# Query-row transposes at the end of every other slot, scatters that wait for the slot's progress, and two quantiser steps moved by one slot

### Which function is being tuned?

```python
x = x + L0_attn(layernorm(x))         # linear attention with decay: state*exp(w) + k*v, 16 heads of 8
x = x + L0_xattn(layernorm(x), ctx)   # 16 heads of 64, 128 context keys and 128 memory keys
x = x + L0_ffn(layernorm(x))          # top 2 of 8 experts, 128 -> 512 -> 128, gelu
x = x + L1_attn(layernorm(x))         # causal, 16 heads of 8, layernorm on each head's q and k
x = x + L1_xattn(layernorm(x), ctx)   # q is x, k and v are ctx, masked where |i - j| > 64
x = x + L1_ffn(layernorm(x))          # FP4 fake-quant of x in blocks of 32, then x_q @ w_q.T + bias
# both attentions of the second layer: softmax(q @ k.T) @ v, then an output projection
```

### What does the change do?

Three edits. The transposes of an even unit's query rows (odd slots) go from before the slot's bank 7 work to the end of the slot; those of an odd unit stay. Each scatter waits for semaphores: up to slot 128 for the normalisation of the slot's attention unit (L1103), and for group 6 at the end of the phase for later steps. The quantiser's second step goes from slot 20 of its group to 19 and its last from 23 to 22 (a group begins at a multiple of 8). The arithmetic stays the same.

```diff
-         "quant0": 18, "quant1": 20, "quant2": 21, "quant3": 23, "ft_bias": 19, "ft": 24, "fmm": 25, "sum": 25, "store": 26}
+         "quant0": 18, "quant1": 19, "quant2": 21, "quant3": 22, "ft_bias": 19, "ft": 24, "fmm": 25, "sum": 25, "store": 26}
...
                             at = GS * g + b
+                            if s <= UNITS:
+                                pool.wait_ge(S["b_nd"], s)
+                            elif g == GROUPS - 2:
+                                if k // 2 == 1:
+                                    pool.wait_ge(S["b_ot"], UNITS - 1)
+                                elif k // 2 == 2:
+                                    pool.wait_ge(S["b_ot"], UNITS)
+                                elif k // 2 == 3:
+                                    pool.wait_ge(S["b_add"], 2 * UNITS // 4 - 2)
                             pool.wait_ge(S["c_pos"], g + 1 + (halved and k // 4))
                             pool.indirect_dma_start(xs, bass.IndirectOffsetOnAxis(slot_in[:, h, at:at + 1], 0),
                                                     rows_of(g, b), None).then_inc(S["c_sc"], 16)
...
+                def query_rows(u):
+                    if 0 <= u < UNITS_H:
+                        local, g, b, r = unit(u)
+                        pe.wait_ge(S["h_max"], 2 * pass_of(u) + 2)
+                        src = xnE if local else qS[:, g % 2]
+                        for t in range(2):
+                            a = 2 * r + t
+                            m = nc.tensor.transpose(qm_bank[:, t * T:(t + 1) * T],
+                                                    src[:, b, 4 * a:4 * a + 4, :].rearrange("p j r -> p (j r)"), ident[:, :])
+                        m.then_inc(S["h_t"], 1)
...
-                    u = s - 1
-                    if 0 <= u < UNITS_H:
-                        local, g, b, r = unit(u)
-                        pe.wait_ge(S["h_max"], 2 * pass_of(u) + 2)
...
-                        m.then_inc(S["h_t"], 1)
+                    if (s - 1) % 2:
+                        query_rows(s - 1)
 
                     g = self_at(s, "qp")
...
                         m.then_inc(S["h7"], 1)
+
+                    if (s - 1) % 2 == 0:
+                        query_rows(s - 1)
```

### What did one profiled run look like?

One profiled execution on the slowest core, in us unless ns is written; L12 is line 12 of the kernel. 1 busy time (PEld: TensorE's weight loads), 2 busy tenths in 40 slices (PEclk: granted clock), 3 DMA queues, 4 the chain that ended last, 5 costly groups with the idle time before them and its releaser, 6 DMA issues.

```text
span 1504.1 us, 42925 instructions
## 1 busy us (share of the span) xinstructions
PE 1315.7 (87%) x15465; PEld 967.3 (64%) x15465; DVE 1148.1 (76%) x2779; ACT 1091.2 (73%) x2900; POOL 597.2 (40%) x679
## 2 busy tenths in 40 slices
PE   4348999999999999899873999888989999999995
PEld 1125666667676766666663999856667776777763
DVE  6999889999999988786555344367688788787765
ACT  2128998999899998899881666657767776867763
POOL 0012424343534433401004544346655665535552
PEclk9999999999999999999996999989999999999997
DMA  6933142423322242020112332230101010000000
GB/s 153 246 97 73 39 92 51 113 57 79 78 66 64 58 103 54 15 79 7 45 31 62 92 95 70 60 122 17 29 14 39 10 39 10 24 24 3 24 10 15
DMA packets 82316, 88.62 MB, mean 59 GB/s; under 512 B 15296, under 2 KB 71488, under 8 KB 77504
## 3 DMA queue, kind: packets, MB, share of 16 engines
q1 hardware_dynamic: 78016, 77.49, 19.7%
q0 software_dynamic: 4096, 8.40, 2.0%
HBM read 64.89 MB, written 17.83 MB: 55 GB/s over the span
## 4 chain that ended last, share of the span: by engine, by line
PE 54%; DVE 27%; issue 8%; ACT 7%; DMA 1%; another core or an unknown queue 1%; POOL 0%; SPq 0%; DVEq 0%; ACTq 0%; POOLq 0%
PE P L1989 6%; PE P L902 5%; PE P L746 5%; PE P L1485 4%; PE P L1518 4%; DVE xnE L2314 3%; DVE qS L2314 3%; PE P L763 3%; PE P L884 3%; PE P L2007 3%; DVE nm L1126 3%; ACT pr L954 2%; PE P L856 2%; PE P L872 2%; PE P L861 2%
## 5 line engine op out<-in xcount | busy, mean ns | idle before, releaser
L954 ACT ACTIVATE pr<-P,nm 128x256 f32<-128x256 f32 x512 | 239.0, 502 | 9.9 <-DVE nm L1126 9.8
L1126 DVE TENSOR_REDUCE nm<-P 128x4 f32<-128x1024 f32 x128 | 156.2, 1220 | 26.3 <-PE P L746 23.6
L2198 ACT ACTIVATE et<-P 128x1024 f32<-128x1024 f32 x128 | 131.1, 1024 | 60.0 <-PE P L1996 59.7
L352 POOL TENSOR_TENSOR rstd<-ve,mhalf 128x1 f32<-128x1 f32 (+2 forms) x81 | 75.4, 934 | 224.7 <-DVE ve L347 224.1
L938 ACT COPY ptS<-P 128x512 f32<-128x512 f32 x256 | 137.9, 598 | 16.8 <-remote 11.5
L746 PE MATMUL P<-kt_w,qt 64*128 64x256 f32 x1024 | 145.3, 402 | 4.5 <-ACT pr L954 4.4
L929 ACT ACTIVATE pr<-pr,ri 128x256 f32<-128x256 f32 x256 | 120.1, 533 | 28.9 <-DVE pr L1103 27.7
L1577 ACT ACTIVATE hT<-P,mixing 128x128 f32<-128x128 f32 x284 | 81.2, 367 | 66.8 <-PE P L1485 57.0
L667 POOL TENSOR_TENSOR kv_qk<-kv_qk,r_w 128x512 f32<-128x512 f32 x48 | 61.0, 1271 | 149.4 <-DVE pr L1103 102.6
L954 ACT ACTIVATION_READ_ACCUMULATOR pr<-P,nm 128x1 f32 x512 | 119.8, 234 | 0.0
L673 POOL TENSOR_TENSOR kv_qk<-kv_qk,mixing 128x512 f32<-128x512 f32 x48 | 61.0, 1271 | 145.8 <-DVE pr L1103 145.8
(11 more groups left out here) (354 smaller groups left out, 3824.6 us busy)
## 6 DMA issues: line engine op xcount, KB each, us to landing
kv_qk<-scr_v SPq DMA_DIRECT2D x16, 1024.0 KB, 8.1
r_w<-scr_r SPq DMA_DIRECT2D x16, 1024.0 KB, 10.9
xt<-scr_xs SPq DMA_DIRECT2D x71, 64.0 KB
scr_ys<-yt SPq DMA_DIRECT2D x71, 64.0 KB
x<-in_x SPq DMA_DIRECT2D x8, 256.0 KB, 9.7
scr_v<-mixing SPq DMA_DIRECT2D x8, 256.0 KB, 2.0
scr_r<-mixing SPq DMA_DIRECT2D x8, 256.0 KB, 2.0
xb<-in_x SPq DMA_DIRECT2D x8, 256.0 KB, 2.9
```

The lines of the kernel that those rows point to most:

```text
L954: e = nc.scalar.activation(pr[:, s % 3, h * KEYS:(h + 1) * KEYS], scores(s)[:, h // 2, (h % 2) * KEYS:(h % 2 + 1) * KEYS], ACT.Exp, bias=n ...
L1126: nc.vector.tensor_reduce(nm[:, s % 3, 0:4].rearrange("p (a h) -> p a h", a=2), scores(s).rearrange("p a (h k) -> p a h k", k=KEYS), AX.X, ...
L2198: nc.scalar.activation(et[:, u % 4, :, :, :], scoresT, ACT.Exp).then_inc(S["h_exp"], 1)
```

### How long did it take before?

| what | value |
|---|---|
| time of the profiled execution | 1506.45 us |
| its span in the trace | 1504.1 us |
| median of three runs | 1510.58 us |
| busy over the span: TensorE, VectorE, ScalarE, GpSimd | 87%, 76%, 73%, 40% |
| TensorE busy, of 100 us, from 1000, 1100, 1200, 1300 us | 89.9, 91.2, 94.0, 95.4 us |
| VectorE busy in the same stretches | 73.0, 83.5, 83.5, 76.4 us |
| ScalarE busy in the same stretches | 69.4, 73.6, 73.8, 71.3 us |
| granted TensorE clock in the same stretches | 0.98, 0.98, 1.00, 1.00 |
| L2106, 256 transposes for qm | 980.9 to 1470.4 us |
| L705, 64 scatters | 288.6 to 817.8 us, 0.96 us each |

### Faster or slower?

New time over old: 0.9901, so faster.

After the change the kernel took 1495.86 us (median of 7 runs, 1491.76 to 1497.65) against 1510.55 us for the kernel before (8 runs, 1508.17 to 1512.37): 14.7 us less, a ratio of 0.9901 with a 95% interval of 0.9886 to 0.9915. The prediction was 1501.5 us with a range of 1492 to 1509.

The account below looks back on a forecast made before the run. The prediction took TensorE to bound the third phase, where the change mostly acts. About 9 us from the late transposes, zero from the scatters and near zero from the quantiser gave 1510.6 - 9 = 1501.5 us, range 1492 to 1509.

Parts of the forecast that it names:

- transposes at the slot's end: Third phase, odd slots: bank 7 work moved ahead fits into the wait for row maxima; about 9 us less.
- scatters wait for the slot: Scatters of the first groups already go two per slot, so pacing changes only groups 4 to 6; zero.
- quantiser's steps one slot earlier: Second step leaves a place where it delays a waited-for maximum, last step enters one: near zero, perhaps 1 us gained.
- pacing them changes only groups 4 to 6; I take zero for it: First groups' scatters already stand two per slot between multiplications waiting for L1103, so pacing the scatters gains nothing.
- 33 to 46 stalled slots: Third-phase slots whose qm transposes wait for row maxima; at 0.44 us each worth 14 to 20 us.
- The half: Of 14 to 20 us about half is taken: next maxima come due sooner, VectorE is 83% busy, ScalarE waits for qm.
- The way to slower that was named: Slots without a stall: batch delays qm 0.44 us, exponentials follow late, quantiser's last step stretches waits in eight groups; 1517 us.
- four stretches: Third phase, each 100 us between 1000 and 1400 us: TensorE is the limit, busy 91 to 95%.

### Why was the prediction right in its number and wrong in most of its reasons?

The kernel went from 1510.55 to 1495.86 us, in the range of 1492 to 1509 and near the 1501.5 us named. But of three terms one was right, and the errors of the other two, -13.2 and about +10 us, largely cancelled: that the number came near was luck. Measured one at a time against 1510.64 us:

| part | predicted | alone | time alone |
|---|---|---|---|
| transposes at the slot's end | -9 us | -9.9 us | 1500.72 us |
| scatters wait for the slot | 0 | -13.2 us | 1497.46 us |
| quantiser's steps one slot earlier | 0 to -1 us | +9.7 us | 1520.36 us |
| sum | -9 us | -13.4 us | measured together: -14.7 us |

With the first two parts together and the quantiser left in place the kernel took 1486.67 us against 1511.39, which is 24.7 us less; 9.9 and 13.2 make 23.1.

**The main cause: scatters in a row stop the other engines.** In the kernel before, GpSimd issued the eight scatters of groups 4 and 5 back to back, 10 us each time. TensorE was idle 3.8 of the 15 us from 627 and 5.6 of the 15 us from 709, and after the second it ran 4.2 us at the granted clock of 0.50. Making the scatters wait for their slots, alone, took both stretches to full TensorE work and the kernel from 1510.64 to 1497.46 us. The dose shows the cause. The kernel times are those of kernels in which only the scatters differ; the last column runs from the `rstd` step on GpSimd ahead of both rows (588.9 us in the kernel before) to the one behind them (752.65 us), in every execution that was traced:

| scatters of groups 4 and 5 | kernel | between the two `rstd` steps |
|---|---|---|
| in pairs | 1497.46 us | 152.3 us, three times |
| in rows of four | 1501.70 us | 157.6 us |
| in rows of eight | 1510.64 us | 163.8, 164.4, 164.8 us |
| in rows of sixteen, half of them to a DRAM tensor that nobody reads | 1531.43 us (before beside it: 1511.39) | 186.7 us |

The three executions with pairs, and those with rows of eight, include kernels with the other two edits, which do not act there. So about 12 of the 13.2 us lie at these two rows.

**The step that failed was "pacing them changes only groups 4 to 6; I take zero for it".** The zero stood there without a reason; alone the part gave 13.2 us. The place was right: groups 0 to 3 go in pairs already, because a multiplication on GpSimd that waits for the slot's normalisation stands between them, and those multiplications end with group 7, before the scatters of group 4. What was never asked is what the unpaced row does to engines that do not wait for its data. The page of before gave a hint: 11.5 us of ScalarE's idle time before L938 were put to "remote", though the program runs on one core. All three of these waits lie in rows of scatters: 1.7 us at 632, 5.9 us at 717 and 4.0 us at 795 us, in a row of six of group 6. In the page after this releaser is gone from the group:

```profile
L938 ACT COPY ptS<-P 128x512 f32<-128x512 f32 x256 | 137.9, 598 | 16.8 <-remote 11.5
```

```profile
L947 ACT COPY ptS<-P 128x512 f32<-128x512 f32 x256 | 138.0, 599 | 6.1 <-PE P L772 5.6
```

**The late transposes were priced right, and by the right mechanism.** The qm transposes of an even unit wait for a row maximum that VectorE is still computing. With the bank 7 batch ahead of them, that batch of 0.44 us runs in the wait, and the distance between two row maxima falls, for instance, from 3.79 to 3.35 us in a slot that stalled. The forecast took one batch for each of 33 to 46 stalled slots, 14 to 20 us, and about half of that, 9 us; alone the part measured 9.9. The trace shows the giving back as well: behind some of these slots the next distance is 0.4 us longer (from 3.72 to 4.15 us). From slot 33 on, the distances that became shorter lost 13.2 us in sum and those that became longer gained 4.9, so more than a third came back. The half was taken and not worked out: the gross gain was under the 14 to 20 us and less of it came back.

**The quantiser was read right and priced wrong.** The prediction had said that the last step moves into a place where it delays a maximum that is waited for, and that the second leaves one, and let the two cancel. They do not: alone the shift costs 9.7 us. In the kernel after, the last step (L327, L329) falls into a slot in which VectorE also takes the steps of the inverse square root:

```profile
1192.91 1.23 DVE L2329 TENSOR_REDUCE xnE<-P 128x8 f32<-128x1024 f32 x1
1194.06 0.58 DVE L377 TENSOR_SCALAR hn<-hn 128x128 int32<-128x128 int32 x1
1194.67 0.58 DVE L379 TENSOR_SCALAR hn<-hn 128x128 int32<-128x128 int32 x1
1195.28 0.61 DVE L384 SCALAR_TENSOR_TENSOR hn<-hn 128x128 f32<-128x128 f32 x1
1195.93 0.29 DVE L386 TENSOR_TENSOR hn<-hn 128x128 f32<-128x128 f32 x1
1196.25 0.29 DVE L387 SCALAR_TENSOR_TENSOR hn<-hn 128x128 f32<-128x128 f32 x1
1196.58 0.69 DVE L327 SCALAR_TENSOR_TENSOR q<-q 128x512 f32<-128x512 f32 x1
1197.31 1.02 DVE L329 TENSOR_TENSOR xf<-q,qs 128x512 f32<-128x512 f32 x1
1198.25 1.21 DVE L2329 TENSOR_REDUCE xnE<-P 128x8 f32<-128x1024 f32 x1
```

From one maximum to the next VectorE works 5.34 us without a pause, in a slot that takes 3.53 us without the shift, and TensorE's transposes wait for the second of these maxima. With the quantiser left in its old place the same slot and the next look so:

```profile
1189.68 1.23 DVE L2329 TENSOR_REDUCE xnE<-P 128x8 f32<-128x1024 f32 x1
...
1193.21 1.23 DVE L2329 TENSOR_REDUCE xnE<-P 128x8 f32<-128x1024 f32 x1
...
1194.84 0.82 DVE L327 SCALAR_TENSOR_TENSOR q<-q 128x512 f32<-128x512 f32 x1
1195.69 0.69 DVE L329 TENSOR_TENSOR xf<-q,qs 128x512 f32<-128x512 f32 x1
1196.30 0.28 DVE L2451 TENSOR_TENSOR xh<-xh,P 128x128 f32<-128x128 f32 x1
1196.62 1.23 DVE L2329 TENSOR_REDUCE qS<-P 128x8 f32<-128x1024 f32 x1
```

Both distances are under 3.6 us: the next slot has room for the 1.5 us. Counted over the phase with the late transposes in place, the distance that the last step lengthens grew by 1.7, 1.8, 1.7 and 1.2 us in four groups in succession, the one behind it by 1.5 us once more in the second of them, and the earlier second step gave 0.5 to 1.4 us back in the same groups after it had taken 0.4 to 0.5. In a later group the second step cost 1.6 us and gave 0.8 back. Over the whole phase this sums to 7.3 us (489.1 against 481.8), of the 10 us by which the whole change is slower than the same without the shift.

**The way to slower that was named**, batches that delay qm in slots without a stall, did not show as a loss: from slot 33 on the late transposes alone made the phase 8.3 us shorter, and no distance grew by over 0.5 us. What it said of the quantiser, a wait stretched by over 1 us, came true in four of the eight groups. (The forecast also read TensorE as busy 91 to 95% of each 100 us; the first of its four stretches has 89.9. Nothing hangs on it.)

**What stays open.** Why a row of scatters stops engines that do not wait for it was not settled. The DMA engines are not full (12% busy in the row of sixteen). It is not one engine's instruction supply that alone runs out: ScalarE, VectorE and TensorE stop twice each, at different moments, within 13 us from 627. Nor does an instruction load on the DMA queues end a stop: the profile shows such loads at 624.5, 642.0, 710.7 and 730.4 us, and TensorE goes on at 639.1 and at 718.4. A signal from TensorE that was due at 711.8 us had effect at 717.8 us. That would fit updates of semaphores that are held up, but not alone, for TensorE also stops inside one batch of sixteen transposes, where the program has no wait:

```profile
637.28 0.72 PE L763 MATMUL P<-ident,pr 64*128 64x64 f32 x10 [1.34 <-issue]
639.14 0.41 PE L763 MATMUL P<-ident,pr 64*128 64x64 f32 x6 [1.14 <-issue]
```

VectorE's short steps without a signal from another engine go on in a row of scatters (L422 to L428, 713.8 to 715.4 us). No run separated these causes. The pacing of group 6 at the end of the first phase was not run apart. ScalarE lost 4.0 us in its row of six, yet between the start of its first scatter and the first load of the second phase lie 35.2 us before and 36.2 us after, so it is not where the gain is.

### What carries over to other kernels?

Ask of an engine off the critical path not only who waits for it but what runs slower while it works: here indirect DMAs back to back cost the other engines some 4 to 6 us for a row of eight, and pairs with a slot's work between them cost nothing that the trace shows. Look up every wait whose releaser cannot exist in the program, such as "remote" on one core. The kernel after still has such waits, 5.1 us on ScalarE (L1586) and 7.5 us on VectorE (L1747) between 954 and 962 us, while GpSimd issues eight indirect gathers (L1440, 949.8 to 960.6 us) and TensorE is busy 12.75 of 17 us; whether spacing those helps was not tried. And when a piece of work moves by one slot, add up the engine's whole work in the slot that takes it: 1.7 us that fit into one slot cost 1.2 to 1.8 us in its neighbour, where 2.4 us of other work already stood.

### What did the runs show of the hardware that was not expected?

- Indirect DMAs from GpSimd, 1.26 us apart and of 128 rows each: in a row of eight TensorE lost 3.8 and 5.6 us, in a row of sixteen 13.0 and 11.8 us, in a row of four 1.2 us (2.5 us for the two rows of a group), in a pair nothing. The stops repeat: the longest on VectorE in the row at 627 us was 3.9 us in the kernel before, in that with the late transposes alone and in that with the quantiser alone.
- A stop has a second price. TensorE had no work from 712.8 to 718.4 us; the granted clock was 0.50, the level of 1.2 GHz, from 715.9 to 722.6 us, and four matmuls that had taken 0.39 us took 0.64. The Trainium skill, TensorE: Matmul & The Clock Gate, section "HAM oscillation — how this bites in real kernels", warns of gaps in TensorE's work for this reason, and the trace agrees.
- The slots of a phase that semaphores tie together repeat closely. Between the kernel before and the three kernels that changed only scatters, 116 to 120 of the 127 distances from one row maximum of the third phase to the next agree within 0.02 us. So such a distance shows an edit of 0.4 us, while seven executions of one kernel spread over 6.6 us (1506.44 to 1513.08).
